# Self attention in a decoder kernel: the score pairs one slot sooner on TensorE, the second normalised piece ahead of the layer norm on VectorE

## The diff under test

In TensorE's list the call that makes the first pair of a batch moves from the front of turn `t + 1` to the last slot of turn `t`, ahead of `turn(v + 1)`; the call that makes the second pair moves from ahead of `turn(v)` to ahead of `turn(v - 1)`. The calls with an odd argument made nothing. In VectorE's list `rest(v - 1)` stands ahead of the layer norm of the next batch instead of behind it. No instruction is added or removed.

```diff
             for t in range(N):
                 v = NG * (t - 1)
-                scores(v)
                 turn(v - 2)
                 weigh(v - 4)
                 if valid(t):
...
-                scores(v + 1)
+                scores(v + 2)
                 turn(v - 1)
                 weigh(v - 3)
                 if valid(t):
                     wait(pe, s.yc, t - 3)
                     pe.matmul(V[0:K, :], m.ck[:, 0, t, :] if cross else xnT[:, t % 2, :], wv[:, :],
                               start=True, stop=True).then_inc(s.vp, 1)
-                scores(v + 2)
                 turn(v)
                 weigh(v - 2)
...
-                scores(v + 3)
+                scores(v + 4)
                 turn(v + 1)
                 weigh(v - 1)
...
                 top(v + 2)
+                rest(v - 1)
                 if valid(t + 1):
                     wait(dve, s.xt, t)
                     normalise(dve, m, xn[:, (t + 1) % 2, :], t + 1).then_inc(s.xn, 1)
-                rest(v - 1)
                 top(v + 3)
```

## The computation

```python
Q = _rope(split_heads(x @ Wq)); K = _rope(split_heads(x @ Wk)); V = split_heads(x @ Wv)
scores = jnp.einsum('bhqd,bhkd->bhqk', Q, K) / jnp.sqrt(jnp.float32(d_k))
scores = jnp.where(causal[None, None], scores, -jnp.inf)
attn = jax.nn.softmax(scores, axis=-1)
out = jnp.einsum('bhqk,bhkd->bhqd', attn, V)
...
x = x + _L0_attn_ref(_layernorm(x, axis=-1), L0_attn_Wq, L0_attn_Wk, L0_attn_Wv, L0_attn_Wo)
```

## Baseline

| what | value |
|---|---|
| median time | 771.6 us |
| time of the profiled execution | 770.01 us |
| its span | 768.2 us |
| row maxima of self attention, first and last start | 19.7 and 156.5 us |
| 82 to 104 us: TensorE matmul busy | 20.02 of 22.00 us |
| the same: VectorE, ScalarE, GpSimd busy | 17.39, 17.32, 10.24 us |
| the same: granted TensorE clock | 1.00 |

### Profiler output for the unedited kernel

The page is one execution under the profiler, slowest core; times in us unless marked ns, Lnnn a source line. Parts: engine busy times, 40 slices in busy tenths (PEclk is TensorE's granted clock), DMA queues, the critical chain, the costliest instruction groups (busy, mean ns, idle before and its releaser), DMA issues. The chain is left out here.

```text
span 768.2 us, 14733 instructions
## 1 busy us (share of the span) xinstructions
PE 668.1 (87%) x4462; PEld 470.8 (61%) x4462; DVE 473.8 (62%) x1297; ACT 449.3 (58%) x1464; POOL 188.7 (25%) x310
## 2 busy tenths in 40 slices
PE   2888888859999999999455899999878989999988
PEld 1565665646456666666343677776546655768688
DVE  4787887763255565665898687878958870212223
ACT  1688787745366556667433588888736766252310
POOL 2344444410022122223211444443112220000000
PEclk9999999979999999999878699999969999999999
DMA  7200000000426664634000000000020000110101
GB/s 218 58 1 3 1 1 3 1 2 0 88 59 150 162 139 125 148 89 102 0 1 0 1 2 1 0 0 0 2 82 1 1 1 15 43 41 27 41 0 55
DMA packets 56232, 31.96 MB, mean 42 GB/s; under 512 B 2290, under 2 KB 54507, under 8 KB 56171
## 3 DMA queue, kind: packets, MB, share of 16 engines
q1 hardware_dynamic: 55451, 30.69, 15.9%
q10 hardware_dynamic: 720, 0.52, 0.2%
HBM read 20.07 MB, written 11.14 MB: 41 GB/s over the span
## 5 line engine op out<-in xcount | busy, mean ns | idle before, releaser
L868 ACT ACTIVATE self_prob<-self_pS,self_mx 128x128 f32<-128x128 f32 x256 | 73.4, 380 | 32.5 <-DVE self_mx L762 32.5
L1640 DVE TENSOR_TENSOR eo<-ex_pE,b 64x512 f32 (+1 forms) x32 | 22.0, 689 | 90.3 <-PE ex_pE L1607 90.1
L1183 POOL TENSOR_TENSOR wide_prob<-wide_prob,wide_rec 128x385 f32<-128x385 f32 (+1 forms) x48 | 41.9, 874 | 136.0 <-DVE wide_rec L1135 136.0
L1622 ACT ACTIVATE ex_hT<-ex_pH,ex_b 128x512 f32<-128x512 f32 x64 | 41.5, 688 | 54.8 <-DVE ex_b L1633 41.4
L1193 ACT ACTIVATE wide_prob<-wide_pS,wide_mx 128x77 f32<-128x77 f32 x256 | 61.1, 349 | 18.9 <-DVE wide_mx L1128 18.6
L628 ACT ACTIVATE cross_prob<-cross_pS,cross_mx 128x77 f32<-128x77 f32 x256 | 62.5, 337 | 10.5 <-DVE cross_mx L530 9.7
L762 DVE TENSOR_REDUCE self_mx<-self_pS 128x4 f32<-128x512 f32 x64 | 43.7, 684 | 28.9 <-PE self_pS L690 28.8
L1607 PEld LDWEIGHTS ex_pE<-w,ex_hT 128*128 128x128 f32 x512 | 58.3, 192 | 3.3 <-issue 3.3
L1607 PE MATMUL ex_pE<-w,ex_hT 128*128 128x128 f32 x512 | 58.3, 275 | 0.0
L1596 PE MATMUL ex_pH<-slotsT,w 128*128 (+1 forms) x128 | 56.2, 593 | 1.6 <-PEq L1415 1.6
L542 DVE SCALAR_TENSOR_TENSOR cross_p<-cross_pT,cross_p 128x512 f16<-128x512 f32 x64 | 43.9, 686 | 18.9 <-ACT cross_p L618 18.6
(11 more groups left out here) (249 smaller groups left out, 1597.5 us busy)
## 6 DMA issues: line engine op xcount, KB each, us to landing
wide_mixed<-wide_mixed_hbm SPq DMA_DIRECT2D x16, 576.0 KB, 4.4
wide_mixed_hbm<-wide_made SPq DMA_DIRECT2D x10, 512.0 KB
w<-in_L_ffn_w_dram SPq DMA_DIRECT2D x16, 256.0 KB, 2.9
wide_mixed_hbm<-wide_made SPq DMA_DIRECT2D x6, 384.0 KB
x<-in_x_dram SPq DMA_DIRECT2D x4, 256.0 KB, 4.7
out_dram<-cb_res SPq DMA_DIRECT2D x4, 256.0 KB, 2.3
wide_mixed_hbm<-wide_made SPq DMA_DIRECT2D x6, 128.0 KB
wide_mixed_hbm<-wide_made SPq DMA_DIRECT2D x7, 104.0 KB
```

Of the source, the lines that this page charges most:

```text
L868: ins = act.activation(prob[:, v % NG, i, :], SC(v)[:, i, :], ACT.Exp, bias=mx[:, v % 2, i:i + 1])
```

## Measured

Change in run time: +0.6%.

The kernel became slower: 776.8 us against 771.4 us, medians of 9 runs each, ratio 1.006 with a 95% interval of 1.004 to 1.008. The profiled execution took 778.52 us with a span of 776.7 us, against 770.01 and 768.2 us before; that is 8.5 us of span where the medians differ by 5.4 us, since single executions of this kernel lie between 773.1 and 778.58 us.

A forecast was written before the change was run, and what follows sets the result against it. No engine is full; a loop of scores, maximum, exponentials, transpose and remainder binds self attention. Turns fall from 8.77 to about 8.1 us, 0.65 us less; over some 14 steady turns 9 us, giving 763 us, range 757 to 770.

The forecast's parts named there:

- Stalls of 0.1 to 0.3 us at each pair: TensorE in self attention: second score needs exponentials one slot sooner, transpose and copy come later; 0.1 to 0.3 us per pair.
- About 8.1 us per turn, 0.65 us less: Self attention turn, from following the engines' lists through: 8.77 us falls to about 8.1 us, 9 us over some 14 turns.
- the 763 us: Predicted time of the whole kernel, with nothing outside self attention changing; range 757 to 770 us.
- The floor of 7.78 us: TensorE's work per self attention turn: 8.77 us less the 0.99 us it stands before a transpose.
- the transpose's wait: TensorE's 0.99 us per turn, named after ScalarE; claimed to come from VectorE's remainder behind the 0.60 us layer norm.
- the gain of 0.5 us: VectorE: the remainder ahead of the layer norm frees the transpose's bank about 0.5 us sooner.
- ScalarE's waits for maxima: Earlier scores give row maxima about 1 us sooner, so ScalarE's 0.84 us wait should mostly go.
- the first maximum of a batch would be held up behind the output reduction: VectorE at the turn's end: next batch's first maximum waits behind the reduction, whose products stand behind scores; no size of its own.
- The way to a slower time: TensorE stands before the earlier second score, delaying transposes and copies; 0.4 us a turn, some 777 us; chance of slower 0.11.

## Afterwards

### Why the prediction was wrong

- The main cause: the second score of each pair waits for exponentials. It now starts 0.47 and 0.75 us behind the first one of its pair, and from there a full score's time passes. The two pairs of a turn (one batch) grow from 1.13 to 1.59 and 1.87 us, 1.21 us per turn, more than the 0.99 us of waiting before a transpose that the new order takes away, so a turn takes 8.95 instead of 8.77 us. With the exponentials taken of a constant tile instead, which leaves out the softmax and frees the score banks before the exponentials, the same order takes 7.75 us per turn and 757.7 us in all, against 776.8 us as it stands.
- "Stalls of 0.1 to 0.3 us at each pair" is the step that failed. It named the right wait and had its size wrong: the pairs grew by 0.46 and 0.75 us. The prediction shows no working for its size; the trace of the change shows where the measured one comes from. From the second score's weights to the mask 1.05 us pass, as much as the whole pair needed before, when its two scores ran side by side; so the whole delay of the later start is added to the pair. And the exponentials end late, 0.36 and 0.63 us after the pair's first score has started. In one pair they wait for the first maximum of a batch, which stands behind the output reduction; in the other they stand behind a copy for which ScalarE waits 0.72 us, since the transposes that feed it are now behind the scores.
- "About 8.1 us per turn, 0.65 us less", and so the 763 us, fall with that step: the 7.78 us of TensorE's work and the measured 1.21 us make 8.99 us, and 8.95 us was measured. The floor of 7.78 us itself held: with the wait taken away the turn was 7.75 us.
- That the transpose's wait was VectorE's and not ScalarE's, as the profile names it, held. With the remainder alone put ahead of the layer norm, and TensorE's list as before, the wait fell from 0.99 to 0.47 us. But that half brought no time, 770.87 against 771.62 us (ratio 0.9948 to 1.0007), because TensorE then waited 0.32 us for ScalarE's copy of the attention output; the gain of 0.5 us that was counted for it is not in the turn (8.75 us).
- That ScalarE's waits for maxima would mostly go held, from 32.5 to 6.9 us over the kernel, but the time was not won: its waits for transposes rose from 4.0 to 26.8 us.
- That the first maximum of a batch would be held up behind the output reduction held, at 1.86 us behind its mask. With that maximum put ahead of the reduction on top of the whole change, the turn was 8.49 us and the time 770.41 us, level with the kernel before (ratio 0.9948 to 1.0008); that delay is 0.46 us of the 1.21 us, and it counts only because the scores wait for exponentials.
- The way to a slower time that the prediction named, TensorE standing before the second score and delaying the copies, is what happened. That its 777 us meet the measured 776.8 us is in part luck: not 0.4 us on each turn but 0.18 us, and in the profiles 2.1 us more in the first turns and 3.5 us in the last ones, where the granted clock was at 0.56 to 0.58. With the first score of a pair made to wait together with the second, the turn (8.97 us) and the time (777.17 us) were about the same; in one execution of that kernel, whose clock fell behind the last scores only, the last turns still lost 2.3 us; the first ones, where a pair took 1.13 us instead of 2.08 us, lost 0.4 us. Why the last turns lose so much is open.

### What to carry to other kernels

Before an instruction is moved ahead on an engine that works in order, write down for every wait it carries when the thing waited for ends, and compare that with the new place; here both waits ended later than the new place came up. Of two matmuls that run side by side, the later start decides when both are done, so moving up only the one that is free brings nothing. And a wait between two matmuls that would overlap shows as longer busy time and not as idle time, as the first is still running (a pair of 1.88 instead of 1.13 us): TensorE's busy share rose from 87% to 89% while it did the same work more slowly.

### What the runs showed of the hardware that was not expected

- Two 32-row scores that start together take 1.13 us; when the second starts 0.75 us after the first they take 1.88 us, with 1.05 us from the second's weights to the next operation, the same as for the pair.
- Four exponentials of 128 x 128 took 1.26 to 1.28 us from a tile in SBUF with a constant bias and 1.14 to 1.17 us from PSUM with the maxima as bias, in the same place of ScalarE's list. Which of the two, the place or the bias, makes the difference was not taken apart.
- In the first turns the matmuls run at about half their later speed (pairs of 2.08 us, four transposes in 1.06 instead of 0.60 us) although the granted clock reads 1.00 there; in the execution with the change this lasts until about 33 us, in the one before the change until about 22 us, and in one with the change and a joint wait of both scores until about 21 us.
